# Reordering a perceiver layer from the program's head to the scans, with one outer product moved to GpSimd

**Profiler page.** How to read it: one execution, slowest core, us unless ns; L and a number is a source line. 1 busy time by engine, 2 the same in 40 slices (tenths; PEclk the granted TensorE clock), 3 DMA queues, 4 the chain that set the end, 5 groups by cost and what they waited for, 6 DMA issues and landing times.

```text
span 369.6 us, 5618 instructions
## 1 busy us (share of the span) xinstructions
PE 339.3 (92%) x2053; PEld 288.0 (78%) x2053; DVE 250.8 (68%) x401; ACT 185.6 (50%) x445; POOL 178.6 (48%) x139
## 2 busy tenths in 40 slices
PE   3999899999999999999999999879877687999996
PEld 2899899999878777777776766879876575879962
DVE  2836554756779687867874554563889999758940
ACT  4245433335366764576567564555599767121000
POOL 1565657579026751995887188420044577200000
PEclk9999999999999999999999999996968999999999
DMA  7544301200086479988864986884007000075000
GB/s 270 172 155 142 128 17 59 70 2 2 0 272 128 126 170 317 275 168 251 355 190 128 333 335 170 273 319 165 2 0 228 2 2 0 2 233 222 2 0 28
DMA packets 25725, 52.79 MB, mean 143 GB/s; under 512 B 3009, under 2 KB 17473, under 8 KB 25186
## 3 DMA queue, kind: packets, MB, share of 16 engines
q1 hardware_dynamic: 23920, 47.84, 42.0%
q10 hardware_dynamic: 1778, 4.59, 3.7%
HBM read 52.16 MB, written 0.26 MB: 142 GB/s over the span
## 4 chain that ended last, share of the span: by engine, by line
PE 76%; DVE 13%; issue 4%; ACT 3%; POOL 2%; POOLq 1%; DMA 1%; DVEq 0%; ACTq 0%
PE bank L987 15%; PE bank L989 14%; PE bank L988 14%; PE bank L1269 7%; DVE dBu L919 5%; PE bank L1023 4%; PE bank L1044 3%; PE bank L1252 3%; PE bank L1012 2%; PE bank L1193 2%; DVE dBu L925 2%; PE bank L1239 2%; PE bank L1160 2%; PE bank L1073 1%; DVE u_c L865 1%
## 5 line engine op out<-in xcount | busy, mean ns | idle before, releaser
L845 DVE TENSOR_TENSOR PL<-bank,PH 128x512 fp32r<-128x512 f32 x68 | 46.5, 688 | 24.1 <-ACT bank L566 20.3
L565 ACT ACTIVATE PH<-bank 128x512 fp32r<-128x512 f32 x68 | 40.7, 599 | 42.6 <-PE bank L989 42.5
L480 POOL TENSOR_TENSOR dBu<-B_b,du 128x2048 f32<-128x2048 f32 x6 | 27.2, 4537 | 43.4 <-DVE dBu L925 43.4
L776 DVE TENSOR_REDUCE part_max<-bank 128x2 f32<-128x512 f32 (+1 forms) x72 | 44.1, 656 | 3.5 <-PE bank L1023 3.3
L1239 PE MATMUL bank<-dBu,ident 128*128 128x128 f32 x256 | 35.0, 301 | 6.8 <-DVE dBu L925 6.6
L566 ACT ACTIVATE bank<-bank 128x512 f32<-128x512 f32 x68 | 40.3, 593 | 0.0
L1239 PEld LDWEIGHTS bank<-dBu,ident 128*128 128x128 f32 x256 | 33.4, 213 | 8.3 <-DVE dBu L925 7.9
L659 ACT ACTIVATE bank<-delta,a_par 128x127 f32<-128x127 f32 x112 | 33.1, 351 | 8.2 <-DVE dBu L919 8.2
L448 POOL TENSOR_SCALAR HH<-c_raw 128x1024 fp32r<-128x1024 f32 x7 | 19.4, 2772 | 25.2 <-PE bank L989 21.7
L919 DVE TENSOR_TENSOR_SCAN dBu<-bank,dBu 128x1024 f32<-128x1024 f32 x14 | 31.3, 2272 | 0.0
L987 PE MATMUL bank<-PH,VH 128*97 128x512 f32 x68 | 29.7, 437 | 0.0
(11 more groups left out here) (168 smaller groups left out, 793.3 us busy)
## 6 DMA issues: line engine op xcount, KB each, us to landing
c_raw<-in_ctx SPq DMA_DIRECT2D x8, 512.0 KB, 5.1
w_gate<-in_gate_w SPq DMA_DIRECT2D x4, 896.0 KB, 4.7
w_up<-in_up_w SPq DMA_DIRECT2D x4, 896.0 KB, 10.0
w_raw<-in_wq SPq DMA_DIRECT2D x4, 768.0 KB, 5.4
WO<-in_wo SPq DMA_DIRECT2D x4, 768.0 KB, 8.1
w_dn<-in_down_w SPq DMA_DIRECT2D x3, 768.0 KB, 11.9
w_inu<-in_w_in ACTq DMA_DIRECT2D x1, 2048.0 KB, 13.7
w_ing<-in_w_in ACTq DMA_DIRECT2D x2, 1024.0 KB, 10.7
```

The source lines that it names most:

```text
L480: pool.tensor_tensor(dBu[i % 3][:], B_b[:], du[:, i:i + 1, :].to_broadcast([P, N, T]), ALU.mult).then_inc(q["dBu_pool"], 1)
L565: act.activation(PH[s % NP][:], scores[s % 3][:, :], ACT.Exp, scale=SCALE)
L776: last = dve.tensor_reduce(part_max[:, 2 * m:2 * m + 2, j], bk[:, 0:2 * w].rearrange("p (g t) -> p g t", g=2), AX_X, ALU.max)
L845: dve.tensor_tensor(PL[s % NP][:], scores[s % 3][:, :], PH[s % NP][:].bitcast(F32), ALU.subtract).then_inc(q["pl_ok"], 1)
```

**Old kernel.**

| what | value |
|---|---|
| median of three runs | 370.17 us (369.14 to 370.29) |
| the profiled execution itself | 371.35 us, its span 369.6 us |
| granted TensorE clock over the span | 0.975 of full speed |
| busy share: PE, VectorE, ScalarE, GpSimd | 92%, 68%, 50%, 48% |
| granted clock, 246.40 to 258.40 us | 0.72, PE busy 10.57 us of 12.00 |
| 258.40 to 271.90 us | VectorE busy 11.01 us of 13.50, ScalarE 9.69 us, GpSimd 0 |
| 271.90 to 316.30 us | VectorE busy 44.30 us of 44.40 |
| 58.00 to 101.00 us | PE busy 42.91 us of 43.00 |

**Computes.**

```python
x = x + xattn(layernorm(x), ctx)      # 16 heads in 4 groups, head width 96
# Mamba block on h = layernorm(x):  D = 1024 channels, N = 16 states, R = 32
u, gate = split(h @ W_in.T)
u = silu(causal_conv(u, 4 taps) + conv_b)
dt, B, C = split(u @ Wx.T)            # each RMS-normalised and weighted
delta = softplus(dt @ Wdt.T + dt_bias)
state = exp(delta[..., None] * A) * state + (delta * u)[..., None] * B   # for each step
y = (sum over N of state * C) + u * D_param
x = x + (y * silu(gate)) @ W_out.T
x = x + ffn(layernorm(x))             # int weights dequantised by group
```

**Patch.** It has these parts. At the head, TensorE gets nine unused matmuls before its first transposes, and VectorE instead of GpSimd makes the low part of the first context chunk. At the end of attention the last two P·V steps are done for one half of the columns, copied out, and then for the other half in another PSUM bank, which VectorE adds. In the Mamba block the convolution pieces, their banks, the buffers and loads of the gate weights, and the order of gate tiles, broadcasts and delta products change. VectorE makes tile 0's outer product from the PSUM banks of B. GpSimd makes `d_diag` and tile 1's outer product, in halves. ScalarE makes both of tile 0's decays before it copies B, and takes the gate's sigmoids later. The last tile's product with C is cut in quarters. The residual enters the PSUM sum through the identity, and the last norm reads PSUM. Row loads of the FFN's scales go ahead of the `w_dn` loads.

```diff
-CONV = ((0, 1), (2, 3), (4, 5), (6,), (7,))
+CONV = ((0,), (1,), (2, 3), (4, 5), (6,), (7,))
...
 # head
+            dve.wait_ge(q["first_high"], 1)
+            dve.tensor_tensor(HL[1][:], c_raw[0][:], HH[1][:].bitcast(F32), ALU.subtract).then_inc(q["first_low"], 1)
             dve.wait_ge(q["wk_split"], 2)
...
+            pe.wait_ge(q["consts"], 1)
+            hold_clock(9)
             start_aux(("xT",))
...
 # end of attention
+                    if v >= NT - 2:
+                        last = mm3(banks[2][0:HK, 0:HALF], VH[:, hd, t, 0:HK], VL[:, hd, t, 0:HK],
+                                   PH[v % NP][:, 0:HALF], PL[v % NP][:, 0:HALF], False, t == KT - 1)
+                        if t == KT - 1:
+                            last.then_inc(q["half_done"], 1)
+                            for u in (t - 1, t):
+                                last = mm3(rest[0:HK, 0:HALF], ...)
+                            last.then_inc(q["rest_done"], 1)
...
-            hold_clock(3)
-            start_aux(("sm", KV - 1))
-            start_aux(("pr", KV - 1, 0))
-            start_aux(("pr", KV - 1, 1))
-            hold_clock(11)
+            for half in range(2):
+                start_aux(("sum", half))
+                start_aux(("pr", KV - 1, half))
+            hold_clock(13)
...
 # TensorE, Mamba block
-            gate_tile(2)
+            gate_tile(3)
+            pe.wait_ge(q["wing_late"], 32)
+            gate_tile(4)
             pe.wait_ge(q["spn_ok"], 1)
             pe.transpose(banks[5][0:R, 0:T], sp[:, 0:R], ident[:]).then_inc(q["tr_filled"], 1)
...
+            pe.wait_ge(q["spn_ok"], 3)
+            broadcast(0)
             pe.wait_ge(q["dt_ok"], 1)
             pe.wait_ge(q["dt_one"], 1)
             delta_products(0)
-            gate_tile(3)
-            pe.wait_ge(q["spn_ok"], 3)
-            for k in range(4):
-                broadcast(k)
-            delta_products(1)
...
+            broadcast(1)
+            broadcast(2)
+            pe.wait_ge(q["delta_ok"], 1)
+            broadcast(3)
+            delta_products(1)
+            delta_products(2)
...
 # ScalarE
             decays(0, 0)
+            decays(0, 1)
+            act.wait_ge(q["dBu_dve"], 2)
             take_bcast(2)
             take_bcast(3)
-            decays(0, 1)
+            softplus_tail(1)
             for k in range(4, 8):
                 take_bcast(k)
...
-            softplus_tail(1)
             decays(1, 0)
             decays(1, 1)
             softplus_tail(2)
-            gate_sigmoid(0)
...
 # VectorE
+            take_bcast(0)
             softplus(0)
-            take_bcast(0)
+            dve.wait_ge(q["bb_filled"], 2)
+            dve.wait_ge(q["du_ok"], 1)
+            grow(0, 0, pairs[0])
             take_bcast(1)
-            dve.wait_ge(q["bb_dve"], 2)
-            dve.wait_ge(q["du_ok"], 1)
-            grow(0, 0)
...
             scan(0, 0)
-            dve.wait_ge(q["bb_act"], 2)
-            grow(0, 1)
+            dve.wait_ge(q["bb_filled"], 4)
+            grow(0, 1, pairs[2])
             dve.wait_ge(q["dBu_dve"], 2)
             scan(0, 1)
-            grow(1, 0)
-            grow(1, 1)
             softplus(1)
...
+            for lo in (N // 2, 3 * N // 4):
+                times_c(DT - 1, lo, lo + N // 4, 2)
             gate_out(DT - 1)
             dve.wait_ge(q["y2_used"], DT)
-            chain(dve.tensor_tensor(x_res[:], banks[2][:, :], x_res[:], ALU.add))
...
 # GpSimd
+            for part in range(2):
+                n = slice(part * N // 2, (part + 1) * N // 2)
+                pool.wait_ge(*((q["bb_act"], 2) if part else (q["bb_dve"], 2)))
+                pool.wait_ge(q["du_ok"], 1)
+                last = pool.tensor_tensor(dBu[1][:, n, :], B_b[:, n, :], du[:, 1:2, :].to_broadcast([P, N // 2, T]),
+                                          ALU.mult)
+            last.then_inc(q["dBu_pool"], 1)
```

More of the change, by code:

```diff
@@ L152, in build @@
         w_inu = at(vl_at + ZB, "w_inu", [P, KD, DI])
-        w_ing = [at(r_at + 2048 + 8192 * half, f"w_ing{half}", [P, KD, DI // 2]) for half in range(2)]
+        w_ing0 = at(r_at + 26624, "w_ing0", [P, KD, DI // 2])
+        w_ing1 = [at(r_at + 10240 + 4096 * part, f"w_ing1{part}", [P, KD, DI // 4]) for part in range(2)]
         mam = Row(r_at + 2048)
@@ L187, in build @@
         scores = [banks[0], banks[1], banks[3]]
+        rest = scores[NT % 3]
+        HALF = G * T // 2
         names = (
@@ L241, in build @@
                 add_aux(it)
-        add_aux(("sm", KV - 1))
         for half in range(2):
+            add_aux(("sum", half))
             add_aux(("pr", KV - 1, half))
@@ L312, in u_bank @@
         def u_bank(i):
-            return banks[(0, 0, 1, 1, 6, 6, 7, 5)[i]]
+            return banks[(0, 1, 6, 6, 7, 7, 0, 5)[i]]
         def bcast(k):
@@ L319, in bcast, with z_of @@
                     banks[(0, 1, 4, 5)[k % 4]][:, :].rearrange("p (i t) -> p i t", i=4))
+        def z_of(k):
+            bank, col = ((5, 0), (6, 2 * T), (7, 0))[k]
+            return banks[bank][:, col:col + (SOFT[k][1] - SOFT[k][0]) * T].rearrange("p (i t) -> p i t", t=T)
         def parts_before(i):
@@ L401, in _ @@
                         load(w_out[m][:], A["w_out"][:, 3 * m:3 * m + 3, :], "wout_in")
+                while unit < by_pool and owner[unit] == h:
+                    load_unit()
                 lo, hi = down_tiles(h)
@@ L442, in _ @@
             pads += [(QL[HD:HK, :, :], 0.0), (VH[:, :, :, HD:VW], 1.0), (VL[:, :, :, HD:VW], 0.0)]
-            for j in range(1, NCH):
+            for j in range(2, NCH):
                 b = (j - 1) % 2
                 pool.wait_ge(q[f"ctx_in{b}"], 16 * ((j - 1) // 2 + 1))
[L446 to L449, removed]
+                pool.wait_ge(q["kv_filled"], kv_items_upto(j - 2))
+                pool.tensor_scalar(HH[j % 2][:], c_raw[b][:], 1.0, None, ALU.mult).then_inc(q["ctx_split"], 1)
+                pool.wait_ge(q["ctx_split"], 2 * j - 3)
                 pool.tensor_tensor(HL[j % 2][:], c_raw[b][:], HH[j % 2][:].bitcast(F32),
                                    ALU.subtract).then_inc(q["ctx_split"], 1)
-                pool.wait_ge(q["ctx_split"], 2 * j)
+                pool.wait_ge(q["ctx_split"], 2 * j - 2)
                 pool.sem_inc(q["raw_free"], 1)
@@ L473, in _ @@
             for u in range(by_pool):
+                if u == QUIET:
+                    pool.wait_ge(q["xn_ok"], 4)
                 dequantise(u)
+            pool.wait_ge(q["head_done"], KV)
+            for i in range(DT):
+                last = pool.tensor_scalar(d_diag[:, i, :], ident[:], d_par[:, i:i + 1], None, ALU.mult)
+            last.then_inc(q["diag_ok"], 1)
+            for part in range(2):
[5 more added lines that the diff above has]
+            last.then_inc(q["dBu_pool"], 1)
             for i in range(2, DT):
@@ L584, in _ @@
                         evac_aux(item)
[L587 to L592, removed]
             act.wait_ge(q["stat_ok"], 2)
@@ L638, in softplus_tail @@
                 sl = slice(*SOFT[k])
[L639 to L642, removed]
+                act.wait_ge(q["delta_filled"], k + 1)
+                chain(act.activation(sig[:, sl, :], z_of(k), ACT.Abs))
                 chain(act.activation(sig[:, sl, :], sig[:, sl, :], ACT.Exp, scale=-1.0))
@@ L684, in _ @@
                 decays(i, 1)
-                if i == 2:
-                    gate_sigmoid(1)
+                if i < 4:
+                    act.wait_ge(q["delta_ok"], len(SOFT))
+                    gate_sigmoid(i - 2)
             act.wait_ge(q["stat_ok"], 3)
@@ L690, in _ @@
             take_nT(2)
+            act.wait_ge(q["xn_ok"], 6)
+            act.activation(x_res[:], banks[2][:, :], ACT.Copy).then_inc(q["x_new"], 1)
             for m in range(ffn_groups()):
@@ L708, in norm_rows @@
             def norm_rows(k):
-                chain(dve.bn_stats(stats[:, 0:6], x_res[:]))
+                x = x_res[:, :] if k < 2 else banks[2][:, :]
+                chain(dve.bn_stats(stats[:, 0:6], x))
                 dve.bn_aggr(stats[:, 6:8], stats[:, 0:6]).then_inc(q["stat_ok"], 1)
@@ L846, in _ @@
                                       ALU.subtract).then_inc(q["pl_ok"], 1)
-            take_aux(("sm", KV - 1))
-            take_aux(("pr", KV - 1, 0))
-            take_aux(("pr", KV - 1, 1))
+            dve.wait_ge(q["o_raw_ok"], KV)
+            dve.wait_ge(q["rest_done"], 1)
+            dve.tensor_tensor(o_raw[:, HALF:], o_raw[:, HALF:], rest[0:HK, 0:HALF], ALU.add).then_inc(q["o_rest"], 1)
+            for half in range(2):
+                take_aux(("sum", half))
+                take_aux(("pr", KV - 1, half))
             norm_rows(1)
@@ L886, in softplus @@
                 sl = slice(*SOFT[k])
-                half = sl.start // 4
                 dve.wait_ge(q["dl_a"], k + 1)
-                z = banks[6 + half][:, (sl.start - 4 * half) * T:(sl.stop - 4 * half) * T]
```

(101 more changed lines are left out.)

56 lines of the change are left out of this document (33 added, 23 removed).

**After the run.** The edit saved 1.2% of the run time.

The changed kernel takes 365.26 us (median of 4, 365.04 to 365.89) against 370.02 us of the kernel before (median of 4, 369.14 to 370.29): ratio 0.9878, 95% interval 0.9858 to 0.9899. That is 4.8 us faster, where 9.3 were forecast; the time itself lies just inside the forecast range of 357.5 to 365.5 us. The profiled execution after took 365.26 us with a span of 363.4 us. The profiled execution before, at 371.35 us, lay 1.3 us above its median, so the two traces differ by 6.2 us and not by 4.8.

A forecast was written before the change was run, and what follows sets the result against it. TensorE was taken to bound projection and attention, then VectorE and ScalarE in turn, then VectorE alone, from the convolution to the last scan. 1.0 + 1.1 + 0.3 + 5.3 + 1.6 = 9.3 us, so 361 us, range 357.5 to 365.5.

The forecast's parts named there:

- Tile 1's outer product goes to an idle GpSimd and costs nothing: Mamba block's start: tile 1's outer product, 2.34 us on VectorE, moves to an idle GpSimd; no cost entered in the sum.
- the losing side: Mamba block: late gate weights leave TensorE idle at lower clock, GpSimd's products stretch tile 1; about 372 us, slower 0.03.
- The reordered lists bring tile 1's scan 5.7 us forward, of which 5.3 stay: Mamba block's start: tile 1's scan moves from 271.91 to about 266.2, bound by ScalarE's copies and decays; 5.3 us stay.
- the forecast gave TensorE 1.0: Mamba block's start: two tiles of delta products behind warm gate tiles give 1.0 us, included in the 5.3.
- The 0.4 us that later tiles were to lose: Mamba scans after tile 1: later tiles lose some of the gain at tile 1's scan, leaving 5.3 us.
- Copying the attention output before the last half columns gains 1.1 us: End of attention: copying o_raw before the last half columns starts projection and residual about 1.1 us earlier.
- The head gains 1.0 us, because VectorE's queue gets 1.2 us longer: Head: filler could halve 5.49 us of products, but VectorE's added low part (about 1.2 us) delays key banks; 1.0 counted.
- The convolution starts a tile earlier: 0.3 us: Mamba convolution: it starts one tile earlier but in more pieces, for 0.3 us.
- The tail gains 1.6 us by quarters and by the residual in PSUM: Tail: quarters let half the last sums run earlier, 0.9 us; the 0.69 us residual add leaves the path.

**Why the forecast was right in direction and wrong in size.**

The main cause of the gain is TensorE, in two places. At the head, nine unused matmuls run while TensorE would wait for the first norm; the 24 products behind them took 2.94 instead of 5.49 us, and without the nine the kernel took 367.26 instead of 365.26 us. At the start of the Mamba block, TensorE delivers the broadcasts of B and C and the delta products earlier: the work for tile 1's scan, counted from the normalisation of dt, B and C, fell from 23.41 to 19.23 us. In the kernel before, the chain of waits in that stretch ran through TensorE from 249.44 to 266.67 us. With tile 1's product back on VectorE and also ScalarE's and VectorE's old lists, the stretch was still 18.69 us, so 4.72 us come from the rest of the change, TensorE's list above all, and not from the two lists. An estimate from that chain's rows: the delta products, gate tiles and broadcasts of B that ran wholly or in part at half speed took 8.8 us, and the same numbers of records later in the same chain about 5.6, so the low clock cost about 3.2 us, and the 16 records of gate tiles that were moved ahead of the normalisation would take about 1.9 us there at full speed. No run separates the two. The granted clock between 246.4 and 258.4 us was 0.72 before the change and 1.00 in the corresponding stretch after it. With two gate tiles taken out of the idle place again, it fell to 0.50 in one stretch and the kernel took 367.21 us, though with a wide spread (364.7 to 369.6).

The largest loss against this gain is the part in the title. GpSimd's outer product for tile 1 was counted as free, and it is not: it held up VectorE and lengthened the same stretch by 2.04 us. In differences of single traces the stretch adds up as 4.72 us from the rest of the change, 0.92 from the two lists and 0.58 from a product that VectorE no longer makes, less 2.04, which gives the 4.18 us measured.

Of the forecast's 9.3 us, 6.2 came in the traces. Missing are 1.85 us at the end of attention, 1.12 at tile 1's scan, 1.04 behind it and 0.34 in the convolution; the head gave 1.16 more. That the time still lies inside the forecast range, by 0.24 us, is owed to the width of the range.

- **Tile 1's outer product goes to an idle GpSimd and costs nothing.** This step failed. GpSimd was idle, but tile 0's scans read decays and products from SBUF while GpSimd reads SBUF. The first scan took 4.33 instead of 2.29 us and a later 256-element product 1.97 instead of 0.42. With GpSimd's product left out, the stretch to tile 1's scan shrank by 2.04 us, from 19.23 to 17.19. With the product on VectorE, which then has 2.33 us more to do, the stretch took 17.77 us and the kernel 364.23 instead of 365.26 us. So that part of the change costs 1.0 us in the medians, whose intervals overlap, and 1.46 in the stretch. The Trainium skill says in "SBUF — State Buffer", section "Who interferes with whom", that a VectorE instruction with two SBUF inputs contends with a GpSimd instruction that reads SBUF, because its second input comes through a read interface that the two engines share. The trace agrees: GpSimd began 0.17 us ahead of the scan, and the scan ended 2.15 us behind GpSimd's end, about one scan's 2.29 us. The scans of later tiles, whose decays lie in PSUM, took 2.27 us each beside GpSimd's 4.5 us products. The danger had been named only as part of the losing side, and was not in the sum.
- **The reordered lists bring tile 1's scan 5.7 us forward, of which 5.3 stay.** The net was 4.18 us. The mechanism was misplaced: of the 5.3 us the forecast gave TensorE 1.0 and the rest to ScalarE's and VectorE's order, which is worth 0.92 us and the 0.58 above; it had no term for the broadcasts of C coming earlier. Without GpSimd's product the stretch would have come to 6.22 us less (23.41 to 17.19), so the sum there was too small by about 0.5 us before the collision took 2.04. The 0.4 us that later tiles were to lose did not show: from tile 1's scan to the last one it took 45.68 instead of 45.61 us.
- **Copying the attention output before the last half columns gains 1.1 us.** It lost 0.75 us. The copy did come 0.79 us earlier, but the split sum takes one more turn of the alternating bank pairs, so the second projection shares a pair with the first and waited 0.76 us for VectorE; the residual was complete 0.40 us later than before, counted from chunk 1. The other 0.34 us lie between the norm's start and the Mamba input products: 3.71 instead of 3.37 us, 0.23 of it in the norm's two steps, 0.97 instead of 0.74 us while GpSimd dequantises. With the end of attention as before, the kernel took 365.89 us (364.88 to 366.87), not told apart from 365.26: there the residual came 0.43 us earlier, but the norm's steps took 1.65 us, and the granted clock was 0.90 between 234 and 248 us.
- **The head gains 1.0 us, because VectorE's queue gets 1.2 us longer.** Mis-sized: 2.16 us. The forecast let the first key banks come free near 17.2 us; VectorE's last step on them ended at 15.98, against 16.99 before. Its queue got shorter, since its cast of the value weights took 0.95 instead of 3.00 us. It had been waiting for GpSimd's subtraction, by its times (12.48 us the end of one, 13.29 of the other); no run put that subtraction back. The row was in the trace, and the forecast carried its 3.00 us over.
- **The convolution starts a tile earlier: 0.3 us.** It gained nothing: 13.83 instead of 13.79 us from the first input product to the normalisation.
- **The tail gains 1.6 us by quarters and by the residual in PSUM.** 0.56 us came. The end of the last sums moved 0.17 us against the scans, since TensorE was busy from 313.84 to 317.58 us behind a tile that had waited for GpSimd. Of the 0.69 us of the residual add 0.26 were lost again: the norm's two steps, which now read PSUM, took 0.99 instead of 0.73 us.
- **The base.** The rows came from an execution of 371.35 us, 1.3 us above the median of 370.02. That much of the traces' 6.2 us is not in the medians' 4.8, and only one trace of the kernel before exists, so where it lay stays open.

The forecast had no term for one more cost. The residual now arrives while GpSimd dequantises, and the norm's two steps, 0.74 us before, took 0.97 us in the changed kernel's trace and 1.32 to 1.92 us in the traces of the six kernels that have a part of the change undone. That GpSimd is the cause is argued from the overlap in time; no run took the dequantisation away.

Chip runs of one kernel differ by about 2 us here (363.3 to 365.7 with the product left out), with different granted clocks and collisions in the traces; single differences under 1 us in the medians are not to be leaned on, and the stretches of the traces, one trace for each kernel, carry those verdicts.

**What to carry to other kernels.**

Work moved to an idle GpSimd is free only if no VectorE instruction beside it is held up. Here those with two inputs from SBUF were (the scan 4.33 instead of 2.29 us); rows with one tile from SBUF were longer beside GpSimd too (the float32 cast 3.00 instead of 0.95, the norm's steps 0.97 instead of 0.74); scans with one operand in PSUM were not. Before moving work there, look in the trace for VectorE rows that are longer beside GpSimd than alone, and put one operand in PSUM or shift the work in time. Work that has to be done anyway, placed in TensorE's idle gap, left the matmuls behind it at a granted clock of 1.00 instead of 0.72, and took that work out of the chain; with the rest of the change outside the two lists that was worth 4.72 us, against 0.92 for reordering the engines downstream. An early start at one end of a chain of alternating buffers can be lost to an added turn: here the copy came 0.79 us earlier and the residual 0.40 us later.

**What the runs showed of the hardware.**

A blocked instruction is recorded as busy: the scan shows 4.33 us of work and no idle time, and only the chain of waits splits it into 2.29 us and 1.97 us of "issue", time in which the profile shows no wait.

```profile
253.92 2.29 DVE dBu L951
256.21 1.97 issue
```

The granted clock in the records is 1.00 over the first 15 us of the kernel before, although its first products took 229 ns and the same form 122 ns behind the fillers: there, durations show TensorE's speed and the clock row does not. In one of the six traces with the nine fillers the products behind them took 4.57 us instead of 2.94, and chunk 1 started at 14.23 us instead of 12.65 to 13.40, so the fillers did not bring full speed at the same moment every time.
